# Four stacked graph layers: the order of sums, mask products and gates in the last pass

## The edit

TensorE sums two units, then makes the mask products of the two. All gates of a block stand in one piece at its end, ahead of the next block's sums; in the last block, only the sums of the last unit and the gates from them come behind the mask gates. ScalarE saves the row sums ahead of the turned rows. VectorE writes its masks in runs between the steps of the cells, five pairs past the block's end, and adds (folds) the mask sums five pairs behind the rows' fold. The last edge cell is finished behind the last rows' fold.

```diff
             def pass2():
                 pe.wait_ge(rows_ready, 2 * NB - 1)
                 for b in range(NB - 1):
-                    for j in range(UN):
-                        if j == 0 and b > 0:
-                            pe.wait_ge(rows_folded, b)
-                        if b == 0 and j == UN - 1:
-                            pe.wait_ge(rows_ready, 2 * NB)
-                        plain_products(b * UN + j)
-                        if j == 0 and b > 0:
-                            gates_above(b - 1)
-                            attended_gates(b - 1)
-                        if j == 2:
-                            if b > 0:
-                                pe.wait_ge(t_ready, b)
-                            else:
-                                pe.wait_ge(rows_ready, 2 * NB)
-                                open_banks(4, 8)
-                            turn_h3(b, 0)
-                        if j == UN - 1:
-                            hidden_gates(b)
-                        mask_products(b * UN + j)
+                    k = b * UN
+                    plain_products(k)
+                    plain_products(k + 1)
+                    mask_products(k)
+                    mask_products(k + 1)
+                    plain_products(k + 2)
+                    if b == 0:
+                        pe.wait_ge(rows_ready, 2 * NB)
+                    plain_products(k + 3)
+                    if b > 0:
+                        pe.wait_ge(t_ready, b)
+                    else:
+                        open_banks(4, 8)
+                    turn_h3(b, 0)
+                    mask_products(k + 2)
+                    mask_products(k + 3)
+                    hidden_gates(b)
+                    attended_gates(b)
+                    gates_above(b)
                 last_block(NB - 1)
 
             def last_block(b):
                 k = b * UN
-                pe.wait_ge(rows_folded, b)
                 plain_products(k)
-                gates_above(b - 1)
-                attended_gates(b - 1)
+                plain_products(k + 1)
                 mask_products(k)
-                plain_products(k + 1)
                 mask_products(k + 1)
-                mask_products(k + 2)
+                plain_products(k + 2)
                 pe.wait_ge(t_ready, b)
                 turn_h3(b, 0)
+                mask_products(k + 2)
                 mask_products(k + 3)
                 hidden_gates(b)
                 gates_above(b)
-                plain_products(k + 2)
                 plain_products(k + 3)
                 attended_gates(b)
...
                     put_bias(b, G4, IT)
+                    if b < NB - 1:
+                        save_a(b)
                     save_hT(b, 0)
                     if b < NB - 1:
-                        save_a(b)
                         save_p(b)
...
             def last_edge(t):
...
-                dve.wait_ge(edge_n_ready, 1)
-                finish_cell(0, t)
...
             def pass2():
-                for m in range(4):
-                    mask(m)
+                def masks(b, lo, hi):
+                    for m in range(b * UN * UC // 2 + lo, min(b * UN * UC // 2 + hi, PER * UC // 2)):
+                        mask(m)
+
+                masks(0, 0, 6)
                 tail2(NB - 1)
-                for k in range(PER):
-                    b, j = divmod(k, UN)
...
+                for b in range(NB):
                     t = slice((b - 1) * IT, b * IT)
+                    if b > 0:
+                        d1(b - 1, t, G4, IT)
+                        d2(b - 1, t, IT)
+                        d3(b - 1, G4, IT, False)
+                        d4(b - 1, G4, IT)
+                    masks(b, 6, 8)
+                    if b > 0:
+                        d5(b - 1, t, IT)
+                        d6(t, IT)
+                    masks(b, 8, 14)
+                    if b < NB - 1:
+                        fold_rows(b)
+                    masks(b, 14, 19)
+                    fold_masks(b)
+                    masks(b, 19, 22)
                 v, t = NB - 1, slice((NB - 1) * IT, NB * IT)
-                fold_masks(v)
                 d1(v, t, G4, IT)
                 d2(v, t, IT)
                 last_edge(t)
                 fold_rows(v)
+                dve.wait_ge(edge_n_ready, 1)
+                finish_cell(0, t)
                 d3(v, G4, IT, False)
                 last_node(v, t)
```

More of the change, by code:

```diff
@@ L1032, in pass2 @@
             def pass2():
-                for m in range(4):
-                    mask(m)
+                def masks(b, lo, hi):
+                    for m in range(b * UN * UC // 2 + lo, min(b * UN * UC // 2 + hi, PER * UC // 2)):
+                        mask(m)
+                masks(0, 0, 6)
                 tail2(NB - 1)
-                for k in range(PER):
-                    b, j = divmod(k, UN)
+                for b in range(NB):
                     t = slice((b - 1) * IT, b * IT)
[L1039 to L1044, removed]
-                        fold_rows(b)
[L1046 to L1062, removed]
+                    if b > 0:
[9 more added lines that the diff above has]
+                    if b < NB - 1:
+                        fold_rows(b)
+                    masks(b, 14, 19)
+                    fold_masks(b)
+                    masks(b, 19, 22)
                 v, t = NB - 1, slice((NB - 1) * IT, NB * IT)
-                fold_masks(v)
                 d1(v, t, G4, IT)
```

## What the kernel has to compute

```python
h = jnp.maximum(_layernorm(x, axis=-1), 0.0)          # 4096 x 64
node_support = jnp.concatenate([(A_node > 0) @ h, (A_node < 0) @ h], axis=1)
edge_output = gru_cell(node_support, h, w_ih_e, w_hh_e, b_ih_e, b_hh_e)
# gat: hw = h @ W; h_plus = (A > 0) @ hw; h_minus = (A < 0) @ hw
#      att = softmax(where(A > 0, e_plus, where(A < 0, e_minus, -9e15)))
edge_support = att * A_edge @ hw
node_output = gru_cell(edge_support, h, w_ih_n, w_hh_n, b_ih_n, b_hh_n)
x = x + d_edge[:, None] * edge_output + d_node[:, None] * node_output
```

## Baseline

| | before |
|---|---|
| time, median of 3 (lowest to highest) | 595.41 us (594.43 to 595.45) |
| profiled execution: own time, span | 595.7 us, 593.6 us |
| TensorE busy, of the span | 566.3 us, 95% |
| VectorE busy | 394.3 us, 66% |
| ScalarE busy | 222.6 us, 38% |
| mean granted clock of TensorE | 0.99 |
| plain sums of the last pass (L495) | 512 instructions |
| mask products of the last pass (L508) | 256 instructions |
| masks (L928) | 128 instructions, 81.5 us |

### Profiler output for the unedited kernel

How to read it: one execution, slowest core, us unless ns; L and a number is a source line. 1 busy time by engine, 2 the same in 40 slices (tenths; PEclk the granted TensorE clock), 3 DMA queues, 4 the chain that set the end, 5 groups by cost and what they waited for, 6 DMA issues and landing times.

```text
span 593.6 us, 6632 instructions
## 1 busy us (share of the span) xinstructions
PE 566.3 (95%) x2346; PEld 247.7 (42%) x2346; DVE 394.3 (66%) x778; ACT 222.6 (38%) x348; POOL 18.7 (3%) x46
## 2 busy tenths in 40 slices
PE   4999998999999999999999999999999999999981
PEld 2235433444344443344335433444444454445530
DVE  5799999980769652769843034658686776858673
ACT  5899749440183810546500000123222231322222
POOL 0000000000000000000000000001100210011000
PEclk9999999999999999999999999999999999999987
DMA  8999897989993008999999990788898898886000
GB/s 306 431 387 416 339 391 285 378 343 424 421 431 137 0 2 347 435 425 416 409 397 431 431 389 4 272 295 314 310 375 308 320 344 332 319 305 245 0 10 9
DMA packets 14102, 180.01 MB, mean 303 GB/s; under 512 B 1648, under 2 KB 1776, under 8 KB 3568
## 3 DMA queue, kind: packets, MB, share of 16 engines
q1 hardware_dynamic: 13680, 178.48, 75.9%
q0 software_dynamic: 384, 1.05, 0.5%
HBM read 178.48 MB, written 1.05 MB: 302 GB/s over the span
## 4 chain that ended last, share of the span: by engine, by line
PE 74%; DVE 16%; ACT 6%; DVEq 2%; issue 1%; DMA 1%; POOL 0%; ACTq 0%
PE PS L381 22%; PE PS L495 19%; PE PS L437 14%; PE PS L508 10%; DVE tally L829 9%; ACT H_buf L624 3%; PE PS L373 2%; PE PS L468 2%; ACT pos L636 1%; PE PS L475 1%; PE PS L342 1%; PE PS L345 1%; PE PS L483 1%; DVE tally L827 1%; DVE pos L928 1%
## 5 line engine op out<-in xcount | busy, mean ns | idle before, releaser
L381 PE MATMUL PS<-ring,H_buf 128*128 128x512 f32 x448 | 195.3, 594 | 0.0
L829 DVE SCALAR_TENSOR_TENSOR tally<-ring,tally 128x2048 bf16<-128x2048 f32 x56 | 128.4, 2292 | 4.5
L381 PEld LDWEIGHTS PS<-ring,H_buf 128*128 128x128 f32 x448 | 84.2, 190 | 105.6 <-issue 105.5
L636 ACT ACTIVATE pos<-ring 128x2048 fp32r<-128x2048 f32 x64 | 122.3, 1911 | 6.0 <-DMA ring<-in_at 1.0
L495 PE MATMUL PS<-ring,H_buf 128*64 128x512 f32 x512 | 118.6, 605 | 0.3 <-issue 0.3
L928 DVE TENSOR_SCALAR pos<-ring 128x1024 fp32r<-128x1024 f32 x128 | 81.5, 688 | 14.4 <-PE PS L508 10.4
L437 PE MATMUL PS<-ring,H_buf 128*64 128x512 f32 x384 | 84.4, 594 | 0.0
L508 PE MATMUL PS<-pos,H3HL 128*128 128x512 f32 x256 | 67.7, 407 | 0.0
L495 PEld LDWEIGHTS PS<-ring,H_buf 128*64 128x64 f32 x512 | 34.3, 138 | 67.8 <-issue 67.8
L508 PEld LDWEIGHTS PS<-pos,H3HL 128*128 128x128 f32 x256 | 45.4, 188 | 23.1 <-issue 13.1
L437 PEld LDWEIGHTS PS<-ring,H_buf 128*64 128x64 f32 x384 | 26.7, 137 | 52.4 <-issue 52.0
(11 more groups left out here) (128 smaller groups left out, 353.4 us busy)
## 6 DMA issues: line engine op xcount, KB each, us to landing
ring<-in_at SPq DMA_DIRECT2D x82, 2048.0 KB, 9.8
ring<-in_at SPq DMA_DIRECT2D x8, 512.0 KB, 8.4
out<-X POOLq DMA_DIRECT2D x8, 128.0 KB, 4.6
W<-in_weights SPq DMA_DIRECT2D x1, 1012.0 KB, 21.0
X<-in_x SPq DMA_DIRECT2D x2, 256.0 KB, 3.4
X<-in_x SPq DMA_DIRECT2D x1, 512.0 KB, 8.7
T<-in_biases SPq DMA_DIRECT2D x1, 225.0 KB, 22.9
```

Of the source, the lines that this page charges most:

```text
L381: ins = pe.matmul(PS[:, bank, :], H_buf[:, u * UC + q, (0, D)[k - 1]:(2 * D, 3 * D)[k - 1]], ring[:, slot, q, :], start=first and q == 0, ...
L636: nc.scalar.activation(pos[:, 0:4, :], ring[:, uses[n][3], h * 4:h * 4 + 4, :], ACT.Sign, accum_out=sgn_col[:, at_ + h:at_ + h + 1]).then_ ...
L829: ins = dve.scalar_tensor_tensor(tally4[:], A, 0.0, tally4[:], ALU.is_gt, ALU.add)
```

## Timing with the edit

Run time went down by 1.5%.

| | changed kernel |
|---|---|
| time, median of 4 (lowest to highest) | 586.17 us (585.81 to 587.14) |
| time before, median of 4 | 595.38 us |
| ratio to before, 95% interval | 0.9851 (0.9834 to 0.9869) |
| profiled execution: own time, span | 586.03 us, 583.9 us |
| TensorE busy, of the span | 557.7 us, 96% |

What follows compares the result with a forecast made beforehand. The prediction took TensorE, which never stops in the steady part of the last pass, as the bound, with VectorE setting the pace in the old last block. 595.4 - 5.2 - 4.6 + 0.1 = 585.7 us, range 583.6 to 589.4.

Steps and rivals of the forecast that it cites:

- An alternation costs 0.42 us: Steady blocks on TensorE: two alternations a block in place of four, 0.85 us less in each of seven blocks, 5.9 us.
- VectorE's chain of gates and its fold are in time: Blocks of the last pass: VectorE's gate chain ends just before mask pair six is wanted; no stall, under 1 us spare.
- the forecast's 5.2 us up to the end of the mask gates: Last pass to the end of its mask gates: net gain 5.9 - 1.5 + 0.8 = 5.2 us.
- The gates moved out of the last block are paid ahead: Last block: 1.5 us of earlier gates now stand ahead of it; first sum to mask gates' end 21.5 us, before 22.3.
- The copy of the row sums comes 4.2 us after the mask gates: End of last block: one plain sweep behind the mask gates, not two; copy after 4.2 us, not 8.8, gaining 4.6 us.
- The edge cell's end behind the fold: End of the kernel: finishing the edge cell behind the fold may give back 0.1 us.
- The way to a loss: Every block: VectorE late, TensorE waits over 1.5 us in each of seven, end gains nothing; about 600 us; slower given 0.04.

## Looking back

### Why the prediction was right

The forecast was 585.7 us in a range of 583.6 to 589.4, and the time was 586.17, from 595.38 before. The main cause of the gain is that TensorE changes half as often between plain sums and mask products while it never stops: a steady block (one of blocks 1 to 6) fell from 25.96 to 25.01 us, and with the two kinds alternating unit by unit again it took 25.75 us, waits for masks aside. The second cause is that one sweep of sums, not two, stands between the mask gates and the copy of the row sums at the end: that stretch fell from 8.71 to 4.13 us. That the sum came out within 0.5 us of the time is in part luck, since terms that the forecast did not have cancelled, as the first two points say.

- *An alternation costs 0.42 us, two fewer a block give 5.9 us over seven blocks.* Right in kind, a little large in size. It was read from instructions that happened to run in a row in the old trace: 0.10 us for the sums and 0.32 us for the mask products. Two sweeps of sums in a row took 7.02 us, 0.14 less than 2 x 3.58, and two mask sweeps 3.85 us, 0.23 less than 2 x 2.04, so it was the mask part that was too large. With the alternation put back unit by unit, and all else kept but the order of some masks, the kernel took 592.8 us, and a steady block took 0.74 us more than the changed one's, waits for masks aside: 0.37 us for each alternation. With sums and products alternating by half units the price was 0.38 us each. The sweeps gave 0.75 us a block, 5.2 us in seven where the forecast had 5.9. In blocks 1 to 6, 0.20 us more a block, which the forecast had not, came from the gates no longer standing behind the sums.
- *VectorE's chain of gates and its fold are in time, by less than 1 us.* Right for blocks 1 to 6: there TensorE had no wait. In the last block, mask pair six was ready some 0.8 us before its weight loads were due, by an estimate from the trace. (VectorE begins its gate chain six pairs past the block's end, not five: the loop writes up to pair 21, and a block has 16.) Wrong for block 0, which the forecast treated like the others. ScalarE puts 1.67 us of biases ahead of the copy of the row sums there, and TensorE lost 1.05 us: with the copy put first, block 1 began 1.05 us earlier. The 0.20 us a block from the gates, 1.2 us in six blocks, hid this loss in the sum, and the 0.36 us by which the last pass began earlier hid part of the 0.7 us that the alternations fell short. So the forecast's 5.2 us up to the end of the mask gates was met (5.15 us), but not by its own terms alone.
- *The gates moved out of the last block are paid ahead, and from its first sum to the end of the mask gates it takes 21.5 us in place of 22.3.* Right: 21.51 and 22.32 us. The moved gates cost 1.40 us, in block 0, where the forecast had 1.5.
- *The copy of the row sums comes 4.2 us after the mask gates in place of 8.8, a gain of 4.6 us.* Right: 4.13 us in place of 8.71. With two sweeps behind the mask gates again, the kernel took 590.0 us and the copy came after 7.06 us, so 2.9 us are the sweep. The other 1.65 us are clock: the two sweeps before took 8.74 us, with a granted clock of 0.50 over about their first 3.1 us, after TensorE had been idle for 2.39 us. The change left 0.24 us of that idle time. At the full clock the two sweeps took 7.09 us. The forecast named that clock but did not size it apart. The Trainium skill, "TensorE: Matmul & The Clock Gate", section "Part 1: The HAM clock gate (the "warmup" mystery)", says that the clock depends on how busy TensorE has lately been; the traces agree, with a fall behind each of the two idle times of 2.4 us. Behind those of 2.27 us, ahead of the value gates, two of four traces show one at once and two do not.
- *The edge cell's end behind the fold may give back 0.1 us.* The trace shows less: from the copy to the end, 12.96 us before and 12.99 after.

The way to a loss, VectorE late in every block, did not come. It came in part where the sums and products alternated by half units: there TensorE stood 3.6 us for masks between 395 and 567 us, and the kernel took 609.4 us, of which 2.2 us are a later start of the last pass.

### What to carry to other kernels

An engine that is busy without a gap can still lose time in the order of its instructions. Compare a sweep between others of another shape with several such sweeps in a row, as long as those that the new order will have: the difference, times the number of changes, is what grouping is worth, as long as the buffers and the engines that feed it can keep up with longer runs. Then check the first and the last turn of the loop by themselves, since work that is done once (opening banks, the last copy) stands there in places that the steady turns don't show.

### What the runs showed of the hardware that was not expected

- Gates of the same size took 0.86 us right behind the sums and 0.66 us behind other gates of the same weight shape: a change of shape goes with about 0.2 us even between two f32 products. Counted as changes of weight shape, a steady block fell from ten to five and by 0.95 us, 0.19 us each; with the alternation put back it had nine and, waits for masks aside, was 0.74 us above the changed one, 0.185 us for each of four.
- A short idle time at the end can take a gain away. With the copy of block 0's row sums put ahead of the biases, the last value gates took 1.67 us at a granted clock of 0.50, where they take 0.92 us at 1.00, so 1.09 us of lead at the copy had shrunk to 0.43 us at the store.
- Executions of the same code can start its last pass up to 2 us apart. In two traces the granted clock was 0.71 and 0.83 from 90 to 100 us, in a pass that no edit touched, and the last pass began 2.2 and 1.1 us later than in the changed kernel, where it was 1.00. A comparison by stretches is free of that, one of total times is not.
